# A two-layer decoder on one core: the last cross attention's queries and keys packed dense at 8 rows a head, two layer norms with row weights done in two passes, and a new instruction order

**Profile.** How to read it: one execution, slowest core, us unless ns; L and a number is a source line. 1 busy time by engine, 2 the same in 40 slices (tenths; PEclk the granted TensorE clock), 3 DMA queues, 4 the chain that set the end, 5 groups by cost and what they waited for, 6 DMA issues and landing times.

```text
span 1007.2 us, 17173 instructions
## 1 busy us (share of the span) xinstructions
PE 864.3 (86%) x6266; PEld 576.3 (57%) x6266; DVE 728.7 (72%) x1704; ACT 593.2 (59%) x1218; POOL 440.1 (44%) x457
## 2 busy tenths in 40 slices
PE   1759997989899879888998989899898998879997
PEld 0524555556767733467774445565675784346785
DVE  3756887688786568887647788787778656879752
ACT  1434894878465654365634478689655565446662
POOL 4332566466344215634223355665635321473420
PEclk9968998989999999899977899899899999989996
DMA  6510000000000000000000000000000000000000
GB/s 98 133 31 0 2 2 1 1 1 2 2 1 2 1 1 0 1 1 1 7 1 16 1 1 2 1 1 2 1 1 1 2 2 1 0 0 1 2 1 21
DMA packets 33645, 8.69 MB, mean 9 GB/s; under 512 B 23555, under 2 KB 33179, under 8 KB 33563
## 3 DMA queue, kind: packets, MB, share of 16 engines
q1 hardware_dynamic: 27840, 7.23, 3.4%
q10 hardware_dynamic: 5723, 0.37, 0.4%
HBM read 6.55 MB, written 1.05 MB: 8 GB/s over the span
## 4 chain that ended last, share of the span: by engine, by line
PE 46%; DVE 32%; ACT 9%; issue 7%; POOL 5%; DMA 1%; SPq 1%; DVEq 0%; POOLq 0%; ACTq 0%
PE psum L896 5%; PE psum L770 5%; PE psum L908 5%; PE psum L778 5%; DVE scratch L1623 4%; DVE nmax L1480 4%; PE psum L927 4%; PE psum L934 3%; ACT room_p L1234 3%; DVE stat L1607 3%; PE psum L755 3%; DVE wide_k L1577 2%; PE psum L1068 2%; DVE scratch L1653 2%; DVE sm L1648 2%
## 5 line engine op out<-in xcount | busy, mean ns | idle before, releaser
L1868 POOL TENSOR_TENSOR room_p<-room_p,rrec 128x1024 f32<-128x1024 f32 (+3 forms) x128 | 159.1, 1254 | 130.8 <-DVE rrec L1484 130.0
L1234 ACT ACTIVATE room_p<-psum,nmax 128x512 f32<-128x512 f32 x256 | 173.0, 700 | 31.7 <-DVE nmax L1480 31.3
L1480 DVE TENSOR_REDUCE nmax<-psum 128x2 f32<-128x1024 f32 x128 | 154.1, 1211 | 17.9 <-PE psum L770 17.7
L1905 POOL TENSOR_TENSOR rstd<-var_eps,minus_half 128x2 f32<-128x2 f32 x96 | 67.4, 702 | 224.0 <-DVE var_eps L1618 212.5
L770 PE MATMUL psum<-wide_k,wide_q 32*128 32x512 f32 x512 | 111.3, 670 | 25.3 <-ACT room_p L1234 15.4
L1923 POOL TENSOR_TENSOR scratch<-scratch,sm 128x616 f32<-128x616 f32 x64 | 77.3, 1215 | 95.9 <-DVE sm L1659 95.9
L778 PEld LDWEIGHTS psum<-ident,room_p 128*128 128x128 f32 x640 | 74.8, 149 | 51.2 <-POOL room_p L1868 24.6
L1359 ACT ACTIVATE wide_v<-psum 77x1024 f32<-77x1024 f32 x64 | 64.7, 1017 | 55.6 <-PE psum L934 55.4
L778 PE MATMUL psum<-ident,room_p 128*128 128x128 f32 x640 | 91.2, 292 | 6.5 <-POOL room_p L1868 4.8
L927 PE MATMUL psum<-wide_k,wide_q 128*128 128x308 f32 x256 | 79.1, 440 | 4.5 <-issue 2.4
L934 PE MATMUL psum<-ident,scratch 128*77 128x128 f32 x512 | 69.3, 280 | 4.0 <-DVE scratch L1653 3.4
(11 more groups left out here) (262 smaller groups left out, 1785.4 us busy)
## 6 DMA issues: line engine op xcount, KB each, us to landing
x_in<-in_x_dram SPq DMA_DIRECT2D x8, 128.0 KB, 2.2
li_a<-in_L_xattn_a_li_w_dram SPq DMA_DIRECT2D x4, 256.0 KB, 4.4
out_dram<-x SPq DMA_DIRECT2D x8, 128.0 KB, 1.9
wq_a<-in_L_xattn_a_wq_dram SPq DMA_DIRECT2D x2, 256.0 KB, 4.3
wo_a<-in_L_xattn_a_li_w_dram SPq DMA_DIRECT2D x2, 256.0 KB, 4.0
wide_o<-in_L_ffn_w_dram SPq DMA_DIRECT2D x2, 256.0 KB, 4.2
moe_w<-in_L_ffn_w_dram SPq DMA_DIRECT2D x2, 256.0 KB
wk_a<-in_L_xattn_a_wk_dram SPq DMA_DIRECT2D x1, 256.0 KB, 5.9
```

The costliest lines, as they stand in the source:

```text
L1234: ins = A(p_ring[:, n % P_RING, g, :], ps[:, k, :], ACT.Exp, bias=nmax[b][:, n % 2, g:g + 1], accum_out=rsum[b][:, n % 2, g:g + 1])
L1480: V.tensor_reduce(nmax[b][:, n % 2, 2 * p:2 * p + 2], ps, AX_X, ALU.max, negate=True).then_inc(*by("row_max", n, p))
L1868: G.tensor_tensor(part_p, part_p, last(rrec[b][:, n % 2, 2 * p:2 * p + 2], T - (n % NT) * P), ALU.mult).then_inc(*by("p_scaled", n, p))
L1905: return G.tensor_tensor(dst, src, minus_half[0:src.shape[0], :].to_broadcast([src.shape[0], n]), ALU.pow).then_inc(*by(*tell))
```

**Starting point.**

| | before |
|---|---|
| time, median of 3 runs | 1008.6 us |
| profiled execution, time | 1008.97 us |
| profiled execution, span | 1007.2 us |
| TensorE (PE) busy | 864.3 us (86%) |
| VectorE (DVE) busy | 728.7 us (72%) |
| ScalarE (ACT) busy | 593.2 us (59%) |
| GpSimd (POOL) busy | 440.1 us (44%) |
| mean granted clock of TensorE | 0.928 |
| chain that ended last | PE 46%, DVE 32%, ACT 9%, issue 7%, POOL 5% |

**Task.**

```python
x = x + rwkv_like(ln(x))                 # token shift, decay scan
x = x + xattn_block(ln(x), ctx)          # LN1(row weights) -> a1 self attention + MLP
                                         # -> LN2(row weights) -> a2 cross attention + MLP
x = x + ffn_fp8(ln(x))
x = x + gated_linear_attention(ln(x))
x = x + cross_attention(ln(x), ctx)      # "xa": 16 heads of 8, 77 context rows of 64 channels
x = x + moe_top2_of_8(ln(x))

def _ln(x, g, b):                        # LN1 and LN2 of xattn_block
    m = jnp.mean(x, -1, keepdims=True)
    v = jnp.var(x, -1, keepdims=True)
    return (x - m) * jax.lax.rsqrt(v + 1e-05) * g + b

# cross attention "xa": D_K = 128 / 16 = 8
qh = (q @ Wq + bq).reshape(B, LQ, 16, 8).transpose(0, 2, 1, 3)
kh = (k @ Wk + bk).reshape(B, LKV, 16, 8).transpose(0, 2, 1, 3)
vh = (v @ Wv + bv).reshape(B, LKV, 16, 8).transpose(0, 2, 1, 3)
attn = softmax(einsum('bhqd,bhkd->bhqk', qh, kh) / sqrt(8))
out = einsum('bhqk,bhkd->bhqd', attn, vh) @ Wo + bo
```

**Modification.** Three things. The queries and keys of xa are now dense: head h has rows 8h to 8h+7, so one matmul of 256 columns a half and one bias copy replace four of each, and one matmul of 77 columns a batch replaces four for the keys. The four groups of spread keys are now masked by 8-row blocks, and each scores matmul reads the same 128 query rows; there are as many scores matmuls as before. The norms LN1 and LN2 were a normalisation, a multiply by the weight row and an add of the bias row, all after 1/sigma. They are now (x - mean) * g, which does not need 1/sigma, and then (that) * (1/sigma) + b. And the scheduler has a second table, LEAN, which shifts each kind of part earlier or later in the comparison, and PLAN has new numbers; both tables come from a search.

```diff
 PLAN = {
-    "a1.d.dve": 0.683, "a1.e.act": 0.508, "a1.g.0.pool": 1.761, "a1.g.1.pool": 1.856, "a1.g.2.pool": 1.3,
...
+    "a1.d.dve": 0.5, "a1.e.act": 0.65, "a1.g.0.pool": 0.65, "a1.g.1.pool": 1.25, "a1.g.2.pool": 0.35,
...
+LEAN = {
+    "a1.d.dve": -0.53, "a1.e.act": -0.98, "a1.g.0.pool": -0.19, "a1.g.1.pool": -0.63, "a1.g.2.pool": -0.94,
...
-        at = chain(h, ("ln1_norm", h), at, ("dve", 2.2), ("pool", 1.03))
+        part(h, ("ln1_pre", h), "dve", 0.5, (("mixed", h), "dve"))
+        at = chain(h, ("ln1_norm", h), at, ("dve", 1.5), ("pool", 0.7))
...
-        at = quarters(h, "xa_q", at, "act", 0.85, "q_xa")
+        at = chain(h, ("xa_q", h), at, ("pe", 0.45, ("one", "q_xa", h)), ("act", 0.4))
...
             start = max([done[k][1] + HOP[k[3]] for k in after] + [offset * b, fit[0] + 0.1, ready])
             behind = sum(at[k] for k in at if k[0] == b)
-            if best is None or (start, behind) < best[0:2]:
-                best = (start, behind, key, fit[1])
+            turn = start + LEAN.get(plan_name(tag, e), 0.0)
+            if best is None or (turn, behind) < best[0:2]:
+                best = (turn, behind, key, fit[1], start)
...
-                    for m_ in range(NM):
-                        mm(ps[:, 0, m_ * CK:(m_ + 1) * CK], fl(wk[t])[:, tok(m_)], ctx_fm[b][:, n, :], start=True, stop=True)
+                    if t == "xa":
+                        mm(ps[:, 0, 0:CK], wk[t][:, :], ctx_fm[b][:, n, :], start=True, stop=True)
+                    else:
+                        for m_ in range(NM):
+                            mm(ps[:, 0, m_ * CK:(m_ + 1) * CK], fl(wk[t])[:, tok(m_)], ctx_fm[b][:, n, :], start=True, stop=True)
...
-                            m = mm(ps[:, k, 0:HG * CK], wide_q[b][:, f, tok(i)], xk_wide[b][:, f].rearrange("p h t -> p (h t)"), start=True, stop=True)
+                            m = mm(ps[:, k, 0:HG * CK], wide_q[b][:, 0 if t == "xa" else f, tok(i)], xk_wide[b][:, f].rearrange("p h t -> p (h t)"), start=True, stop=True)
...
-                yield from quarters("xa_q", "q_xa", fl(wq["xa"]))
+                ps, full = room("q_xa", h)
+                mm(ps[:, 0:TH], wq["xa"][:, :], fm1_h[b][h], start=True, stop=True).then_inc(*full)
+                yield "xa_q", h
...
-                            for n in range(2):
-                                m = 2 * j + n
-                                ins = A(wide_q[b][:, m, half(h)], ps[:, half(n)], ACT.Identity, bias=xa_bq[:, m:m + 1], scale=DS ** -0.5)
...
+                A(wide_q[b][:, 0, half(h)], ps[:, 0:TH], ACT.Identity, bias=xa_bq[:, 0:1], scale=DS ** -0.5).then_inc(*free)
...
-                def affine_rows(ln, g_row, b_row):
-
-                    dve.wait_ge(*at("normed", ln, h))
-                    V.tensor_tensor(y_n, normed, bc(g_row, 2), ALU.mult).then_inc(*step())
-                    dve.wait_ge(*stepped())
-                    V.tensor_tensor(y_n, y_n, bc(b_row, 2), ALU.add).then_inc(*step())
-                    dve.wait_ge(*stepped())
+                def centre_rows(ln, src, g_row):
+
+                    for n in range(2):
+                        ins = V.scalar_tensor_tensor(y_n[:, n, :], src[:, n, :], mean_var[:, n, 0:1], g_row, ALU.subtract, ALU.mult)
+                    ins.then_inc(*by("centred", ln, h))
+
+                def scale_rows(ln, b_row):
+
+                    dve.wait_ge(*at("rstd", ln, h))
+                    dve.wait_ge(*at("centred", ln, h))
+                    for n in range(2):
+                        ins = V.scalar_tensor_tensor(y_n[:, n, :], y_n[:, n, :], rstd[b][h][:, n:n + 1], b_row, ALU.mult, ALU.add)
+                    ins.then_inc(*step())
+                    dve.wait_ge(*stepped())
...
-            for t in (wk["xa"], wv["xa"], xa_bk, xa_bv, wq["xa"], wo["xa"], xa_bq):
+            for t in (wv["xa"], xa_bv, wo["xa"]):
...
+                    if t == "xa":
+                        G.tensor_tensor(xk_wide[b].rearrange("p f h t -> p (f h) t"), bc(xk[t][b], H), last(hb[:, :, 0], CK), ALU.mult).then_inc(*by("keys_spread", t))
```

More of the change, by code:

```diff
@@ L69 @@
[L69 to L74, removed]
@@ new lines @@
+    "ffn_hid.act": 0.62, "ffn_hid.pe": 1.12, "ffn_norm.act": 0.1, "ffn_norm.dve": 0.31, "ffn_norm.pe": 0.6,
+    "gla.c.dve": 1.23, "gla.g.pe": 1.35, "gla.q.pool": 0.72, "gla.s.pe": 2.82, "gla.u.dve": 1.85,
+    "gla_exp.act": 2.1, "gla_in.act": 0.91, "gla_in.dve": 1.65, "gla_in.pe": 1.55, "gla_log.act": 0.99,
+    "gla_log.dve": 0.56, "gla_norm.act": 0.1, "gla_norm.dve": 0.55, "gla_norm.pe": 0.28, "gla_out.dve": 0.51,
+    "gla_out.pe": 0.27, "gla_out.pool": 0.36, "gla_ready.dve": 1.72, "gla_rms.act": 1.64, "gla_rms.dve": 1.04,
@@ new lines @@
+    "gla_rms.pe": 0.88, "gla_soft.act": 0.96, "gla_sq.act": 0.94, "gla_sq.dve": 2.04, "gla_sq.pe": 2.82,
+    "gla_sum.act": 1.28, "in_norm.act": 0.92, "in_norm.dve": 1.09, "in_norm.pe": 0.16, "in_stats.dve": 0.66,
+    "in_stats.pool": 0.81, "keys_a2.pool": 1.89, "keys_xa.pool": 2.85, "ln1_norm.dve": 2.37,
+    "ln1_norm.pool": 0.53, "ln1_pre.dve": 0.19, "ln2_norm.dve": 1.27, "ln2_norm.pool": 1.12,
+    "ln2_pre.dve": 0.65, "mix_kv.act": 1.12, "mix_kv.pe": 1.65, "mix_norm.act": 0.56, "mix_norm.dve": 0.23,
@@ new lines @@
+    "mix_norm.pe": 0.35, "mix_scan.dve": 1.4, "mixed.dve": 0.48, "mixed.pe": 1.06, "mixed.pool": 0.94,
+    "moe_gates.dve": 1.07, "moe_gates_fm.act": 0.29, "moe_gates_fm.pe": 0.19, "moe_hid.act": 1.31,
+    "moe_hid.pe": 0.33, "moe_mix.dve": 0.54, "moe_mix.pe": 1.27, "moe_norm.act": 0.18, "moe_norm.dve": 1.98,
+    "moe_norm.pe": 0.15, "moe_out.dve": 0.36, "moe_out.pe": 2.96, "moe_rnorm.pool": 1.04, "moe_route.pe": 0.8,
+    "moe_top.act": 0.04, "moe_top.dve": 0.6, "prep.act": 0.25, "prep.dve": 0.71, "prep.pool": 3.08,
@@ new lines @@
+    "prep_c.dve": 0.32, "prep_w.act": 1.14, "prep_w.pe": 0.49, "shift.dve": 1.64, "shift.pe": 1.54,
+    "shift.pool": 0.98, "ungated.pool": 0.82, "xa.e.act": 1.17, "xa.m.dve": 1.7, "xa.o.act": 0.87,
+    "xa.p.pool": 1.82, "xa.r.dve": 1.56, "xa.s.pe": 1.75, "xa.t.pe": 0.93, "xa.v.pe": 0.58, "xa.x.act": 0.84,
+    "xa_norm.act": 0.25, "xa_norm.dve": 0.65, "xa_norm.pe": 0.3, "xa_out.dve": 1.99, "xa_out.pe": 2.53,
+    "xa_out.pool": 0.61, "xa_q.act": 0.14, "xa_q.pe": 0.35, "y_a1.pool": 1.28, "y_a2.pool": 0.7,
@@ new lines @@
+    "y_b1.pool": 0.97, "y_b2.pool": 2.68, "y_xa.pool": 1.26,
+}
+LEAN = {
[13 rows of a table added]
+    "ck_a2.pe": 0.1, "ck_xa.act": 0.77, "ck_xa.pe": 1, "ck_xa.pool": 1, "ctx_norm.act": 0.85,
+    "ctx_norm.dve": -0.4, "ctx_norm.pe": -0.09, "ctx_stats.dve": -0.53, "ctx_stats.pool": 0.37,
+    "ffn.dve": -0.32, "ffn.pe": -0.52, "ffn.pool": -0.06, "ffn_hid.act": 0.94, "ffn_hid.pe": -0.01,
+    "ffn_norm.act": 0.96, "ffn_norm.dve": -0.83, "ffn_norm.pe": 0.77, "gla.c.dve": -0.31, "gla.g.pe": -0.11,
+    "gla.q.pool": -0.41, "gla.s.pe": 0.63, "gla.u.dve": -0.15, "gla_exp.act": 0.33, "gla_in.act": -1,
+    "gla_in.dve": 0.39, "gla_in.pe": -0.46, "gla_log.act": 0.41, "gla_log.dve": 0.5, "gla_norm.act": -0.84,
+    "gla_norm.dve": 0.82, "gla_norm.pe": -0.07, "gla_out.dve": -0.95, "gla_out.pe": -0.11, "gla_out.pool": 1,
+    "gla_ready.dve": 1, "gla_rms.act": -0.85, "gla_rms.dve": -0.3, "gla_rms.pe": 1, "gla_soft.act": 0.03,
+    "gla_sq.act": 0.72, "gla_sq.dve": 0.14, "gla_sq.pe": -0.38, "gla_sum.act": -0.65, "in_norm.act": -0.23,
+    "in_norm.dve": 1, "in_norm.pe": 0.44, "in_stats.dve": 1, "in_stats.pool": 0.93, "keys_a2.pool": -0.64,
+    "keys_xa.pool": -1, "ln1_norm.dve": -0.73, "ln1_norm.pool": -0.15, "ln1_pre.dve": 0.38,
+    "ln2_norm.dve": 0.28, "ln2_norm.pool": 1, "ln2_pre.dve": 0.37, "mix_kv.act": -0.73, "mix_kv.pe": 0.28,
+    "mix_norm.act": -0.66, "mix_norm.dve": -0.46, "mix_norm.pe": 0.39, "mix_scan.dve": 0.56,
+    "mixed.dve": 0.29, "mixed.pe": -0.36, "mixed.pool": -0.04, "moe_gates.dve": 0.46,
+    "moe_gates_fm.act": 0.67, "moe_gates_fm.pe": -0.01, "moe_hid.act": -0.58, "moe_hid.pe": -1,
+    "moe_mix.dve": 0.82, "moe_mix.pe": 0.27, "moe_norm.act": -0.54, "moe_norm.dve": 0.01, "moe_norm.pe": -0.4,
+    "moe_out.dve": 1, "moe_out.pe": 1, "moe_rnorm.pool": 0.75, "moe_route.pe": 0.48, "moe_top.act": 0.95,
+    "moe_top.dve": 0.47, "prep.act": 0.5, "prep.dve": -0.25, "prep.pool": 0.02, "prep_c.dve": -0.6,
+    "prep_w.act": 0.96, "prep_w.pe": -0.47, "shift.dve": 0.29, "shift.pe": -0.8, "shift.pool": -0.06,
+    "ungated.pool": 0.51, "xa.e.act": -0.35, "xa.m.dve": 0.93, "xa.o.act": -0.45, "xa.p.pool": -0.93,
+    "xa.r.dve": -0.7, "xa.s.pe": -0.25, "xa.t.pe": 0.81, "xa.v.pe": 1, "xa.x.act": -0.12,
+    "xa_norm.act": -0.92, "xa_norm.dve": 0.47, "xa_norm.pe": 0.09, "xa_out.dve": 0.05, "xa_out.pe": 0.67,
+    "xa_out.pool": 0.8, "xa_q.act": 0.91, "xa_q.pe": -0.1, "y_a1.pool": -0.19, "y_a2.pool": 0.57,
+    "y_b1.pool": -0.35, "y_b2.pool": 0.9, "y_xa.pool": 0.28,
@@ L189, in middle @@
         at = attention_out("a1", h, (("a1", "o", A1_STEPS - 1), "dve"), True)
-        at = chain(h, ("ln2_norm", h), at, ("dve", 2.2), ("pool", 1.03))
```

(74 more changed lines are left out.)

37 lines of the change are left out of this document (9 added, 28 removed), and 37 rows, old and new, of tables (LEAN, PLAN).

**Predicted.** The prediction took TensorE, busy for 864 of 1007 us, to bound the kernel. Queries 11, keys 1.5, norms 3, start 1 and order 2 summed to 18.5 us saved, giving 990 us, between 973 and 1006.

**After the run.** Run time went down by 4.3%.

The changed kernel takes 966.2 us (median of 4 runs, 960.1 to 968.6) against 1009.55 us for the kernel before (4 runs). The ratio is 0.957, 95% interval 0.951 to 0.962.

What follows compares the result with a forecast made beforehand.

Steps and rivals of the forecast that it cites:

- The order was sized at 2 us: Whole kernel: the new order can recover or add to TensorE's 143 us idle; 2 us gain, some 12 either way.
- 11 us for the query projection: Last cross attention's queries, both passes: dense layout removes 15.4 us of TensorE, of which 11 counted as saved.
- 1.5 for the keys: Last cross attention's key projection: dense layout removes 3.4 us of TensorE, of which 1.5 counted as saved.
- 3 for the norms: LN1 and LN2: 0.8 us less latency in each of 16 norms, mostly covered by the other lane; 3 us saved.
- 1 for the start: Start of the kernel: fewer loads and memsets give a microsecond at most.
- The one-for-one rule: Last 107 us, TensorE busy for 97.8: its own work there comes off the end nearly one for one.
- the 12.5 forecast for it: Dense layout of the last cross attention: 11 us for queries and 1.5 for keys.
- DVE's busy time: Norms: two-pass form shortens latency, but DVE's busy time falls by few us only.
- the scores matmuls of the last cross attention: Last cross attention: scores matmuls stay as many and as long as before, so nothing is gained there.
- The strongest counter-case: Where lanes interlock: worse order adds some 25 us idle against 16 saved, 1018 us; slower by over 0.5%: 0.11.

**Why the prediction was wrong.**

The main cause of the 43 us is the new order of the instructions. Put on the work of before it takes the kernel from 1009.9 to 989.3 us (20.7), and with the new work in both from 1006.3 to 966.2 (40.1). The new work by itself, in the order of before, gives 3.7 us (1009.9 to 1006.3). So about 21 us are the order's whatever the work, 4 are the work's whatever the order, and some 19 come only if both are there; in the profiled executions a good part of this last effect is a higher granted clock of TensorE, as told below.

**The order was sized at 2 us.** This is the step that failed. The prediction said that the order can recover some of TensorE's 143 us of idle time or add to it, that the profile does not say which, and put 2 us on it, with some 12 either way. It gave 20.7 us with the work of before, by recovering 38.5 us of idle time, of which half came off the end (TensorE's busy time rose by 19.2 us for the same number of matmul records). A good part of it could be seen before the change. In the kernel before, TensorE was busy for 1.38 of the 10 us between 50 and 60 us while DVE was busy for 9.45, as the four half-batches of both lanes went through LN1 and the norm behind it; it idled 15.6 us there in four gaps, and then did the projections of both lanes in one block of 22 us before the first scores. The two lanes, in step, asked for DVE together and then for TensorE together. In the new order one lane runs ahead, TensorE is busy for 9.77 of the same 10 us, and the first scores start at 65.3 instead of 87.2 us. With only the front (the first pass up to the self attention's queries, keys and values) put back in the order of before, the kernel took 987.1 us: the front is worth 20.9 us with the new work, and some 18 with the old (1007.6 to 989.3, measured at different times, between which the kernel before moved from 1009.9 to 1008.5). The norms have some 3 us of the 22 at the first scores: with the old norms back in the new order, all else equal, the scores started at 69.4 instead of 66.1 us. The front alone, on the order and the work of before, took 990.6 to 1009.4 us in four runs, too wide a spread to price it.

**The work was summed up as a number of its own.** I forecast 11 us for the query projection, 1.5 for the keys, 3 for the norms and 1 for the start, 16.5 in all, as if they held in any order. In the new order they were worth more, 23.1 us: with four query and key projections and copies again the kernel took 981.0 us, so the dense layout gives 14.8 us, and with the old norms as well 989.3, so the norms give 8.3, more than twice what I allowed. In the order of before the same work gave 3.7 us, and nothing at the start, where the first scores stood at 87.2 us with and without it. In the profiled execution of that kernel the last transpose of the last cross attention ended at 961.6 us instead of 964.3, and the experts' stage behind it took 49.1 us instead of 42.9 with TensorE's granted clock at 0.68 instead of 0.79; in the first pass the same stage took 39.6 instead of 34.0, at 0.63 instead of 0.78.

**The clock in the experts' stage had no term.** Busy time times granted clock stays the same in these pairs of the second pass (29.6 and 29.7 us), so the longer stage is the same work at a lower clock. In the new order it went the other way: from the kernel with four query projections to the changed one the stage fell from 53.7 to 49.5 us in the second pass, at 0.73 and 0.80, with equal instructions. Between the profiled executions the new work is worth 25 us more in the new order than in the old, and 16 of them lie in this stage. These are single executions, and the clock moves from run to run. By pairs of runs with equal mean clocks I estimate that the new work would be worth 8 to 12 us in the order of before, instead of 3.7. What lowers the clock in this stage was not tested, so how much of the 19 us is the order's and how much the clock's stays open.

**The gain of the later order needs the new work.** The later order alone, with the front and the work of before, took 1007.6 us, a ratio of 0.998 with an interval of 0.994 to 1.001. With the new work it is worth 19.2 us (1006.3 to 987.1). Alone it gains in the middle of the passes (134.2 and 134.0 us instead of 140.7 and 142.1 from the last score of the self attention to the linear attention's gather) and loses nearly as much in the stages with the last cross attention and the experts: 149.1 us for the last stretch instead of 143.0. With the new work that stretch is 140.5; of the 8.6 us between, 5.0 lie up to the last transpose, where the query matmuls are, and the rest behind it, at a clock of 0.79 instead of 0.73. That it loses there because it is laid out for one query matmul a half and then holds four fits the 5.0 us, and was not shown otherwise.

**The one-for-one rule was too high.** The prediction said that at the end of the run, with TensorE busy for 97.8 of 107 us, its own work comes off nearly one for one, and counted 11 of 15.4 us for the queries in both passes. In the new order some 6.8 us of query matmuls were removed in either pass, and the stretch with the last cross attention became 4.9 us shorter in the second pass and 4.1 in the first. That the dense layout still gave 14.8 us, more than the 12.5 forecast for it, is not to the credit of the sum: in the profiled executions it gave 10.7, and 4.6 of these are the experts' stage at a higher clock.

**What was right.** TensorE's idle time was named as what an order could recover. DVE's busy time hardly moved (728.7 to 727.4 us), and the scores matmuls of the last cross attention gave nothing. The strongest counter-case, that the new tables would interlock the lanes worse, had the size of the order's effect (25 us against 21), with the wrong sign.

What stays open: the leans were not tried without the new plan numbers or the other way round, so it is not known which of the two tables found the order. The scheduler was also changed in a third place, which the description of the change leaves out: it now counts two preparing parts of ScalarE as users of the exponential table; this was never tried alone. The gain of the later order in the middle of the passes was located, but not traced to single parts.

**What to carry to other kernels.**

Before giving a new static order "about zero", look in the profile for stretches in which the bounding engine is empty and one other engine full: 10 us at 1.38 against 9.45, inside 15.6 us of idle time, was the sign here, and lanes that go in step were the reason. Price removed work and order together: here the same edit was worth 3.7 us in one order and 23.1 in the other. To tell the two apart, freeze the sequence and the bank choices as a list, and put the old work into the same parts. Then compare a stage whose instructions did not change: if its busy time moved, read the granted clock beside it before crediting the edit.

**What the runs showed of the hardware that I had not expected.**

The time of one and the same program moves with its mean granted clock. The kernel with the order of before and the new work had ten runs, from 999.4 us at a mean granted clock of 0.930 over 1006.6 at 0.919 to 1012.5 at 0.914 and 1017.0 at 0.915. The clock does not say all: the kernel before took 1008.7 us in one run and 1019.5 in another, both at 0.928. A difference of less than 1% between two orders on one core should be read with the clock beside it.

A busy TensorE did not keep the full clock. In the first pass of the same kernel the experts' stage shows 37.55 of 39.60 us busy at a granted clock of 0.63, against 1.00 in the second pass's cross attention, where it was busy for 52.8 of 59.6 us.

The clock that the profile prints is not always the rate at which TensorE ran. The kernel with the front order and the work of before and the later order new, timeline and stretch:

```profile
29.93 1.99 PE L1066 MATMUL psum<-ctx_fm,wk_xa 64*128 64x77 f32 x8
31.72 1.91 PE L1070 MATMUL psum<-wv_xa,ctx_fm 64*77 64x512 f32 x2
...
29.00:45.00 16.00, 16.00 (x49) 9.47 (x49) 5.72 (x26) 6.04 (x18) 4.91 (x6) 1.00 0.58 145
```

Kernel before, the same instructions:

```profile
30.68 1.11 PE L744 MATMUL psum<-ctx_fm,wk_xa 64*128 64x77 f32 x8
31.64 1.02 PE L745 MATMUL psum<-wv_xa,ctx_fm 64*77 64x512 f32 x2
...
29.00:45.00 16.00, 14.81 (x82) 9.76 (x81) 11.69 (x42) 9.26 (x25) 5.29 (x6) 1.00 0.64 159
```

Both stretches print 1.00, and the matmuls take 1.99 and 1.91 us in one, 1.11 and 1.02 in the other: a ratio of 1.8 to 1.9, near the two between the clock's levels of 1.2 and 2.4 GHz. Right behind this stretch that execution is 5.2 us late (the same group of matmuls of `WoT` starts at 49.2 instead of 44.0 us), its first query projections take 9.63 instead of 8.21 us, and its first scores stand at 93.8 us instead of 87.2, with the same front order. A mean clock of a whole run is made of the same records, so the estimates at equal clocks above are rough. The Trainium skill, page "TensorE: Matmul & The Clock Gate", section "Seeing it yourself", says that the recorded events of the clock gate have been observed to be unreliable on trn2 and should be cross-checked. This pair of rows agrees: durations of equal matmuls are the better witness.
